# Six of the element-pair sums taken as squared differences on TensorE and ScalarE

## The diff under test

Six of the 24 whole jobs leave VectorE's list, all with channel 0 as their first operand, two of them with channel 1 as their second. For each, TensorE writes `a - b` into PSUM (ident times `a`, minus times `b`) in four parts: three of 3 banks x 5 rows x 94 columns and one of 1 bank x 2 rows. ScalarE squares each part out of PSUM with an accumulated sum; GpSimd adds the four sums. This comes ahead of the term steps on TensorE, in the same two sets of three banks; the term steps begin when all 24 parts have been squared. Two masks let the distance of these pairs be the sum itself. The clamps of channels 0 to 2 follow sums 27, 31 and 34 of the 40 that are left.

```diff
 sort_pairs()
+NAPART = 6
+APART, WHOLE = WHOLE[:NAPART], WHOLE[NAPART:]
+APART_J = [divmod(job[0] - NI, NJ) for job in APART]
...
-CLAMP_AT = {VEC_READS[0] + 3: 0, VEC_READS[1] + 3: 1, VEC_READS[2] + 3: 2}
+CLAMP_AT = {27: 0, 31: 1, 34: 2}
...
+APART_ROWS = [(r, TERM_BANKS, TERM_ROWS) for r in range(0, WR - TERM_BANKS * TERM_ROWS, TERM_BANKS * TERM_ROWS)]
+APART_ROWS.append((TERM_BANKS * TERM_ROWS * len(APART_ROWS), 1, WR - TERM_BANKS * TERM_ROWS * len(APART_ROWS)))
+PARTS = len(APART_ROWS)
+APARTS = NAPART * PARTS
...
+                pool.wait_ge(s_part, APARTS * (L + 1))
+                link(pool.tensor_tensor(apart[:, :, 0:2], apart[:, :, 0:2], apart[:, :, 2:4], ALU.add))
+                for n, job in enumerate(APART):
+                    ins = pool.tensor_tensor(stat[:, job[0]:job[0] + 1], apart[:, n, 0:1], apart[:, n, 1:2], ALU.add)
+                ins.then_inc(s_apart, 1)
...
+                def square_apart(k):
+
+                    n, part = divmod(k, PARTS)
+                    act.wait_ge(s_term, STEPS_PE * L + k + 1)
+                    if k:
+                        act.wait_ge(s_part, APARTS * L + k)
+                    _, used, rows = APART_ROWS[part]
+                    src = banks[:, TERM_BANKS * (k % 2):TERM_BANKS * (k % 2) + used, 0:rows * WM]
+                    act.activation(squares[:, 0:used, 0:rows * WM], src, ACT.Square, accum_out=apart[:, n, part:part + 1])\
+                        .then_inc(s_part, 1)
...
                 edge(0)
-                inside(0)
-                inside(1)
+                square_apart(0)
+                square_apart(1)
                 edge(1)
+                square_apart(2)
                 square(0)
-                inside(2)
-                inside(3)
+                square_apart(3)
                 edge(2)
-                for c in range(1, CG):
-                    square(c)
-                    inside(2 * c + 2)
-                    inside(2 * c + 3)
-                sign(0)
-                inside(TERMS - 2)
-                inside(TERMS - 1)
-                for c in range(1, CG):
+                for k in range(4, APARTS):
+                    square_apart(k)
+                    if k % PARTS == 1 and k // PARTS < CG:
+                        square(k // PARTS)
+                for c in range(CG):
+                    for k in range(TERM_STEP):
+                        inside(TERM_STEP * c + k)
                     sign(c)
...
-                link(dve.scalar_tensor_tensor(out=d, in0=sums[:, NI:NSTAT].rearrange("p (n j) -> p n j", j=NJ),
-                                              scalar=-2.0, in1=d, op0=ALU.mult, op1=ALU.add))
+                products = sums[:, NI:NSTAT].rearrange("p (n j) -> p n j", j=NJ)
+                links_of(dve.tensor_tensor(d, d, keeps[:, :, :], ALU.mult),
+                         dve.tensor_tensor(products, products, times[:, :, :], ALU.mult))
+                link(dve.tensor_tensor(d, d, products, ALU.add))
...
                 pe.wait_ge(s_f, GN * (L + 1))
+                for k in range(APARTS):
+                    n, part = divmod(k, PARTS)
+                    _, ca, ra, wa, cb, rb, wb = APART[n]
+                    first, used, rows = APART_ROWS[part]
+                    if k >= 2:
+                        pe.wait_ge(s_part, APARTS * L + k - 1)
+                    for b in range(used):
+                        to = banks[:, TERM_BANKS * (k % 2) + b, 0:rows * WM].rearrange("p (r w) -> p r w", w=WM)
+                        for lhs, c, r, w in ((ident, ca, ra, wa), (minus, cb, rb, wb)):
+                            r += first + b * rows
+                            ins = pe.matmul(to, lhs[:, :], fa[:, c, r:r + rows, w:w + WM],
+                                            start=(lhs is ident), stop=(lhs is minus))
+                    ins.then_inc(s_term, 1)
+                pe.wait_ge(s_part, APARTS * (L + 1))
```

More of the change, by code:

```diff
@@ L148 @@
 VEC_READS = [max(n + 1 for n, job in enumerate(VEC_SUMS) if c in (job[0][0], job[1][0])) for c in range(CG)]
-CLAMP_AT = {VEC_READS[0] + 3: 0, VEC_READS[1] + 3: 1, VEC_READS[2] + 3: 2}
+CLAMP_AT = {27: 0, 31: 1, 34: 2}
 TERM_ROWS, TERM_BANKS = 5, 3
 TERM_STEP = RI // (TERM_ROWS * TERM_BANKS)
+APART_ROWS = [(r, TERM_BANKS, TERM_ROWS) for r in range(0, WR - TERM_BANKS * TERM_ROWS, TERM_BANKS * TERM_ROWS)]
+APART_ROWS.append((TERM_BANKS * TERM_ROWS * len(APART_ROWS), 1, WR - TERM_BANKS * TERM_ROWS * len(APART_ROWS)))
+PARTS = len(APART_ROWS)
+APARTS = NAPART * PARTS
 TERMS = CG * TERM_STEP
+STEPS_PE = APARTS + TERMS
+assert APARTS % 2 == 0
 EDGE_STEPS = 14
@@ L238, in build @@
         core_sum, at = area(at, len(SHARED))
+        squares = work[:, 0:TERM_BANKS * TERM_ROWS * WM].rearrange("p (b e) -> p b e", b=TERM_BANKS)
+        apart, _ = area(TERM_BANKS * TERM_ROWS * WM, NAPART * PARTS)
+        apart = apart.rearrange("p (n k) -> p n k", k=PARTS)
         nb, at = area(0, NSLOT * GT)
@@ L247, in build @@
         ident = sb("ident", [P, P])
+        minus = sb("minus", [P, P])
+        keeps = sb("keeps", [P, len(PAIRS), NJ])
+        times = sb("times", [P, len(PAIRS), NJ])
         halfsum = sb("halfsum", [P, P])
@@ L316, in build @@
         s_edges = sem("edge_step_done")
+        s_part = sem("apart_squares_summed")
+        s_apart = sem("apart_sums_ready")
         s_stat = sem("element_sums_ready")
@@ L464, in _ @@
             pool.memset(halfsum[:, :], 0.0)
+            link(pool.memset(keeps[:, :, :], 1.0))
+            link(pool.memset(times[:, :, :], -2.0))
+            for n, j in APART_J:
+                pool.memset(keeps[:, n, j:j + 1], 0.0)
+                pool.memset(times[:, n, j:j + 1], 1.0)
             pool.memset(other_half[:, :], 0.0)
@@ L490, in _ @@
                                     base=0, pattern=[[-1, P]], channel_multiplier=1))
-            for to, value in ((by_half, 0.5), (by_128, 128.0)):
+            for to, value in ((by_half, 0.5), (by_128, 128.0), (minus, -1.0)):
                 link(pool.tensor_scalar(to[:, :], ident[:, :], value, None, ALU.mult))
@@ L557, in _ @@
                 pool.memset(xa[0:64, :, RA - 1, :], 0.0).then_inc(s_cover, 1)
+                pool.wait_ge(s_cover, 2 * (L + 1))
+                pool.wait_ge(s_part, APARTS * (L + 1))
[3 more added lines that the diff above has]
+                ins.then_inc(s_apart, 1)
                 def fetch(n):
@@ L578, in margins @@
                         .then_inc(s_sel, 1)
-                pool.wait_ge(s_cover, 2 * (L + 1))
                 pool.wait_ge(s_where, L + 1)
@@ L671, in inside @@
                 def inside(k):
-                    act.wait_ge(s_term, TERMS * L + k + 1)
+                    act.wait_ge(s_term, STEPS_PE * L + APARTS + k + 1)
                     c, r = divmod(k, TERM_STEP)
@@ L696, in sign @@
                         act.wait_ge(s_cadd, STRIPS * (L + 1))
-                    act.wait_ge(s_term, TERMS * L + TERM_STEP * (c + 1))
+                    act.wait_ge(s_term, STEPS_PE * L + APARTS + TERM_STEP * (c + 1))
                     act.wait_ge(s_gram, NSUM * L + VEC_READS[c])
@@ L1168, in _ @@
                 pe.wait_ge(s_stat, L + 1)
+                pe.wait_ge(s_apart, L + 1)
                 pe.matmul(sums_ps, halfsum[:, :], stat[:, :], start=True, stop=True).then_inc(s_comb, 1)
```

## What the kernel has to compute

```python
def _L1_conv_ref(feature):                       # feature: (4, 64, 96, 96), group-normalised
    G = 16; K = 3
    ...
    slices = [feature[:, :, ki:ki + Hm, kj:kj + Wm] for ki in range(K) for kj in range(K)]
    patches = jnp.stack(slices, axis=2)
    motif = patches.reshape(B, G, Cg * 9, L).reshape(B, G, 9, Cg, L)
    gram = jnp.einsum('bgjcl,bgjdl->bgjcd', motif, motif)
    sq = jnp.einsum('bgjcl,bgjcl->bgjc', motif, motif)
    d2 = sq[..., :, None] + sq[..., None, :] - 2.0 * gram
    ...
    nn_idx = jnp.argmin(d2, axis=-1)
    u_max = jnp.max(nn_idx, axis=-1)
    c_max = jnp.sum(nn_idx == u_max[..., None], axis=-1).astype(feature.dtype)
    motif_nn = jnp.take_along_axis(motif, u_max[..., None, None], axis=3)
    term = jnp.floor(motif * motif_nn * c_max[..., None, None] / Cg)
    out_ser = motif * batch_mask + term
    ... # folded back with nine shifted additions
```

## Where the time went without the edit

| | |
|---|---|
| profiled execution, its own time | 1432.43 us |
| its span | 1430.6 us |
| VectorE busy | 1218.6 us (85%) |
| ScalarE busy | 762.4 us (53%) |
| TensorE matmul busy | 611.9 us (43%) |
| long pair sums (line 950), both layers | 68, 323.2 us, mean 4812 ns |
| first layer: first term matmul starts | 195.5 us |
| first layer: first long pair sum starts | 207.9 us |
| first layer: last clamp starts | 395.34 us, takes 5.07 us |

### Its profile

The page is one execution under the profiler, slowest core; times in us unless marked ns, Lnnn a source line. Parts: engine busy times, 40 slices in busy tenths (PEclk is TensorE's granted clock), DMA queues, the critical chain, the costliest instruction groups (busy, mean ns, idle before and its releaser), DMA issues.

```text
span 1430.6 us, 10474 instructions
## 1 busy us (share of the span) xinstructions
PE 611.9 (43%) x2654; PEld 321.1 (22%) x2654; DVE 1218.6 (85%) x1439; ACT 762.4 (53%) x553; POOL 450.9 (32%) x475
## 2 busy tenths in 40 slices
PE   0765159100025656565307741590000265555564
PEld 0332024000013333333203320240000133333332
DVE  5888099999879999999548880999998799989995
ACT  0441066222159998988304410662222599979984
POOL 2554032000035544545005530320000445434550
PEclk9998569655559999999758975796555689989998
DMA  7049800101133333332380498001011333373344
GB/s 277 0 49 116 100 0 0 67 0 67 67 126 106 91 95 102 95 99 77 78 198 0 53 112 99 1 0 67 0 67 67 127 104 98 89 207 89 108 119 125
DMA packets 17590, 119.62 MB, mean 84 GB/s; under 512 B 4896, under 2 KB 5152, under 8 KB 14752
## 3 DMA queue, kind: packets, MB, share of 16 engines
q1 hardware_dynamic: 7488, 67.32, 22.2%
q0 software_dynamic: 10080, 52.08, 12.7%
HBM read 61.97 MB, written 28.70 MB: 63 GB/s over the span
## 4 chain that ended last, share of the span: by engine, by line
DVE 56%; DMA 15%; issue 11%; PE 11%; SPq 3%; ACT 2%; POOL 2%; DVEq 1%; ACTq 0%; POOLq 0%
DVE work L950 23%; DVE work L360 12%; PE banks L1123 7%; DMA act_a<-shared 7%; DMA work<-factors,where 6%; PE banks L1186 3%; DVE work L1043 3%; DVE act_a L1055 3%; DVE shared L937 3%; SPq L442 2%; DVE work L1047 2%; DVE shared L902 2%; DVE act_a L831 1%; DVE work L1046 1%; DVE work L831 1%
## 5 line engine op out<-in xcount | busy, mean ns | idle before, releaser
L564 POOL DMA_INDIRECT work<-factors,where x126 | 259.7, 2061 | 593.2 <-DVE where L1031 349.1
L360 DVE SCALAR_TENSOR_TENSOR work<-work,weight,shared 128x2016 f32<-128x2016 f32 (+2 forms) x252 | 400.6, 1620 | 28.2 <-POOL work L577 21.3
L727 ACT ACTIVATE work<-work 128x2016 int16<-128x2016 f32 x168 | 315.0, 1876 | 87.0 <-DVE work L360 87.0
L950 DVE CUSTOM_DVE_ANT_1 work<-shared 128x4418 uint8<-128x4418 f32 (+2 forms) x68 | 323.2, 4812 | 0.1
L1186 PE MATMUL banks<-work,by_half 128*128 128x336 f16 x1008 | 188.1, 327 | 284.0 <-DVE work L1043 161.1
L731 ACT ACTIVATE work<-work 128x2016 f16<-128x2016 int8 x112 | 211.1, 1885 | 3.5
L1186 PE MATMUL banks<-work,by 128*128 128x336 f16 x1008 | 183.0, 321 | 0.0
L1186 PEld LDWEIGHTS banks<-work,by_half 128*128 128x128 f16 x1008 | 91.1, 103 | 376.4 <-DVE work L1043 195.6
L701 ACT ACTIVATE work<-shared 128x4704 int8<-128x4704 f32 x8 | 33.0, 4124 | 226.2 <-DVE stat L950 226.2
L783 DVE BATCH_NORM_STATS2 work<-shared x256 | 100.1, 460 | 30.3 <-DMA shared<-act_a 25.4
L1169 PE MATMUL banks<-stat,halfsum 128*128 128x90 f32 x4 | 1.5, 470 | 270.3 <-DVE stat L971 270.3
(11 more groups left out here) (150 smaller groups left out, 866.8 us busy)
## 6 DMA issues: line engine op xcount, KB each, us to landing
factors<-shared SPq DMA_DIRECT2D x8, 2352.0 KB, 7.0
act_a<-shared SPq DMA_DIRECT2D x32, 576.0 KB, 34.0
shared<-in_x_dram SPq DMA_DIRECT2D x2, 4608.0 KB, 18.5
shared<-act_a SPq DMA_DIRECT2D x16, 576.0 KB, 10.8
out_dram<-act_a SPq DMA_DIRECT2D x6, 1008.0 KB, 11.4
work<-factors,where POOLq DMA_INDIRECT x126, 5.0
out_dram<-act_a SPq DMA_DIRECT2D x2, 912.0 KB, 16.4
out_dram<-act_a SPq DMA_DIRECT2D x2, 336.0 KB, 4.0
```

The source lines that it names most:

```text
L360: eng.scalar_tensor_tensor(out=pt[:, m % NBUF, k0:k1 + 1, :], in0=wins, scalar=weight[:, j:j + 1], in1=f, op0=ALU.mult, op1=ALU.mult).then ...
L564: pool.indirect_dma_start(nb[:, n % NSLOT, at:at + size], None, kept[L].rearrange("p (e o) -> (p e) o", o=1), IndirectOffsetOnAxis(where[: ...
L727: act.activation(first.bitcast(I16), pt[:, m % NBUF].rearrange("p k e -> p (k e)"), ACT.Copy, bias=-0.5, scale=2.0).then_inc(s_q, 1)
L950: dve.tensor_tensor_reduce(out=spare[:, n % 2, 0:rows, 0:width], in0=fa[:, ca, ra:ra + rows, wa:wa + width], in1=fa[:, cb, rb:rb + rows, w ...
```

## Timing with the edit

Change in run time: -2.4%.

| | before | after |
|---|---|---|
| median | 1431.95 us (4 runs, 1430.13 to 1434.69) | 1398.65 us (4 runs, 1396.56 to 1399.41) |
| ratio | | 0.9763, 95% interval 0.975 to 0.9776 |
| span of the profiled execution | 1430.6 us | 1397.6 us |
| TensorE matmul busy | 611.9 us | 793.9 us |
| ScalarE busy | 762.4 us | 817.5 us |

A forecast was written before the change was run, and what follows sets the result against it. VectorE's gapless pair sums were taken to set the neighbour stage's end. Each layer gives 28 us less 9 to 10 of waiting and a few tenths, 17 to 18; two layers 35: 1432 - 35 = 1397 us, 8 in 10 between 1384 and 1413.

The forecast's parts named there:

- Six sums of 4.67 us leave VectorE's chain, 28 us a layer: Neighbour stage: six pair sums of 4.67 us leave VectorE's gapless chain, 28 us in each layer, landing on TensorE and ScalarE.
- TensorE needs about 15 us and 1 us of waiting for a pair, and ends the six near 295 us: Moved pairs: three 470-column steps and a small one each, about 15 us plus 1 us waiting; six end near 295 us.
- VectorE reaches the first clamp near 310.6 us and waits some 9 us: Channel 0's clamp, behind sum 27: VectorE arrives near 310.6 us, sign and absolute value near 319, some 9 us of waiting.
- about ready: Later clamps: they find their signs about ready; channel 3's terms end near 357 us, the last sum near 370.
- 17 to 18 us for each layer, 35 us in all: Each layer gains 28 less 9 to 10 us, plus a few tenths for small operations; two layers give 35 us.
- the forecast's few tenths: Cost in each layer of two more small operations: a few tenths of a us.
- the fold: Work behind the last clamp, which was to end near 383 instead of 400 us; the fold itself was forecast unchanged.
- TensorE keeps its full clock: TensorE's stream of parts and term steps: full clock once busy, so channel 0 has its terms near 310 us.
- the strongest way to the other side: TensorE's 146 us stream per layer at mean clock 0.72 ends 57 us later; kernel about 1486 us; chance of slower 0.06.

## Looking back

### Why the prediction was right, and what its sum left open

**The main cause.** The kernel became 33.3 us faster because twelve long sums left VectorE, whose uninterrupted list of sums and clamps set the end of the neighbour stage; they are worth 55.8 us (measured with the six comparisons left out altogether: 1376.38 us against 1432.16). Some 22 us of this does not arrive at the end, because the same comparisons are now done by TensorE and ScalarE. About 20 us of it comes back as waits of VectorE: 8.63 and 1.11 us at the clamps of channels 0 and 1 in the first layer, 9.34 and 1.10 us in the second, because TensorE does the six pairs ahead of the term steps, and the sign of channel 0 stands behind those. With the clamps merely set two long sums later the kernel took 1381.09 us: 17.6 us of the 20 returned, with not one matmul moved, and 2.2 us of waits were left.

**Six sums of 4.67 us leave VectorE's chain, 28 us a layer.** Right: without the comparisons the kernel took 55.8 us less, and two times 28 is 56.

**TensorE needs about 15 us and 1 us of waiting for a pair, and ends the six near 295 us.** Right: the squares of the sixth pair end at 294.4 us. A pair took 16.26 us where a channel's square falls in it and 15.99 where none does. The absolute value of channel 0 was forecast to be done near 319 us and was done at 318.6.

**VectorE reaches the first clamp near 310.6 us and waits some 9 us.** Right: 8.63 us, its last sum before it ending at 310.0 us. The next clamp, whose sign was to be "about ready", waited 1.11 us more. That the wait, and not the amount of work, is the price was tested: with four pairs moved instead of six VectorE has two more long sums in each layer, the waits vanish, and the kernel takes 1397.54 us, as before that edit.

**17 to 18 us for each layer, 35 us in all.** The stage gained 18.2 and 17.4 us, 35.6 together, as forecast. The kernel gained 33.0 us between the two profiled executions. Two more small operations on the masks make the way from the last clamp to the neighbour places 4.14 us instead of 3.78, 0.7 us in two layers, and that was in the forecast's few tenths. The other 1.9 us stand in the fold, which the forecast took as unchanged: in the first layer, from the start of its first product to the start of its last addition, it took 290.65 us after and 288.79 before, in one profiled execution of each. 35.6 less 0.7 less 1.9 is 33.0 us. That the change lengthens the fold is not shown. No edit here touches it, and over all six kernels profiled it lies between 288.07 and 290.65 us without following the added work: the kernel with four pairs moved has 288.07, the one with all the added work and all the sums 289.83, the one without the added work 288.74. Four executions of the changed kernel alone differ by 2.9 us.

**TensorE keeps its full clock.** Right, and with it the strongest way to the other side fell, a stream at a mean clock of 0.72 and 1486 us. The granted clock was 0.83 in the first 10 us of the stream and 1.00 in the windows looked at after them, idle spells of about 1 us in every pair included. The Trainium skill, "TensorE: Matmul & The Clock Gate", section "What's actually happening", says that the lower clock is the resting state and that activity releases it; this trace agrees, with 0.50 in the 15 us ahead of the stream and 1.00 within it.

**No contention.** The forecast has no term for the added work slowing another engine. That holds: with all of it done and all 34 long sums kept on VectorE as well, the kernel took 1432.71 us, 1.0 of before (0.999 to 1.0009).

### What to carry to other kernels

Work that leaves the limiting engine is worth its length only up to the point where that engine next waits for the one that took it over. Work out both arrival times at every meeting point, here the clamp: VectorE at 310 us, the sign at 318.6. Where the helper is late, first move the meeting point back in the limiting engine's own order, which gave 17.6 us here at no cost. As long as the meeting point stands, moving more work to the helper gives nothing: a third less of it gave the same time (1397.54 us). Once it had been moved back, the last third was worth 16.5 us. Then look at the next meeting point: the helper's path was by then only 1.80 us ahead of the last sums, and a pair takes TensorE 16 us, so a seventh pair would be late there (an estimate). Whether some term steps ahead of the pairs would serve better than later clamps was not tried.

### What the runs showed of the hardware

- VectorE's sums kept their length beside the matmuls and squares, but not beside GpSimd's additions. The second and fourth long sums of the first layer took 6.27 and 5.67 us instead of 4.66 and 4.75, in the kernel before and after alike; the job behind them, a long sum before and a one-row sum after, took 5.68 instead of 4.75 and 1.17 instead of 0.30 us. In each case GpSimd's additions to the activation ran beside them. The timeline of the kernel after:

```profile
210.29 3.94 POOL L572 TENSOR_TENSOR act_a<-act_a,work 128x768 f32<-128x768 f32 x1 [11.19 <-ACT work L690]
212.49 6.27 DVE L989 CUSTOM_DVE_ANT_1 work<-shared 128x4324 uint8<-128x4324 f32 x1
...
218.86 10.91 POOL L576 TENSOR_TENSOR act_a<-act_a,work 128x360 f32<-128x360 f32 x2 [4.63 <-ACT work L695]
223.12 5.67 DVE L989 CUSTOM_DVE_ANT_1 work<-shared 128x4418 uint8<-128x4418 f32 x1
...
228.72 1.17 DVE L989 CUSTOM_DVE_ANT_0 work<-shared,work 128x94 uint8<-128x94 f32 x1
229.82 0.30 DVE L989 CUSTOM_DVE_ANT_0 work<-shared,work 128x94 uint8<-128x94 f32 x1
```

  The short sum that begins at 228.72 us ends at 229.8, just as GpSimd's addition does (218.86 + 10.91 = 229.8), and the next one takes 0.30 us. The row of 10.91 us is two additions, the first shown from 218.86 to 224.17 us. The third long sum, from 218.68 to 223.12 us, lies beside it and took its usual 4.51 us; the fourth, begun at 223.12, took 0.92 us too long. So the two seem to take turns rather than to share: the addition is shown as running while it waits, and VectorE loses some 0.9 us for each of them. The Trainium skill, "SBUF — State Buffer", section "SBUF: two separate sides", says that VectorE and GpSimd share a pair of ports as an exclusive lock, and that a VectorE operation with two inputs in that memory takes part in it against a GpSimd operation that reads there; these rows agree with it, with the 0.92 and 0.87 us above, but no run here isolated it.
- Float32 matmuls against an identity are a costly way to subtract: a pair took TensorE some 16 us, where VectorE's sum of products took 4.68 us. It paid since TensorE was idle for most of this stage: before, its matmuls were busy for 60 of the 205 us from 195 to 400 us.
